# One block instead of six: meetings of all engines removed, first loads spread between stores, small constant transfers behind the inputs

## The chip, the cores and the metric

The kernel runs on one core of a Trainium2 chip. The time is device microseconds (us) of one execution, taken as the median of several runs. The engines named below are PE (matrix products), DVE, ACT and POOL (element-wise work; ACT also functions such as exp), and SP, which here issues nearly all DMA transfers. PE's clock has two levels, 1.2 and 2.4 GHz; the profile gives the granted level as a share of the upper one (0.50 or 1.00).

## What is computed

Two residual layers on x of shape (4, 1024, 256), 16 heads of 16, all in fp32. The reference, cut to its core:

```python
def attn0(x):                                   # layer 0
    q, k, v = (x @ w.T + b for each)            # heads split, then rotary embedding on q and k
    probs = softmax(rope(q) @ rope(k).T * Dh ** -0.5)
    return (probs @ v) @ out_w.T + out_b
def ffn(x):                                     # layer 1
    a = rmsnorm(x) * ln1_w;  q, k, v = a @ Wq.T, a @ Wk.T, a @ Wv.T
    attn = causal_softmax(q @ k.T / sqrt(Dh)) @ v
    mod = 0.1 * tanh((attn @ Wo.T) @ A)
    h = rmsnorm(x) * ln2_w
    gate = silu(h @ W_in.T + mod * (h @ A) @ B)
    return x + (gate * (h @ W_up.T)) @ W_down.T
x = x + layernorm(attn0(layernorm(x)))
x = x + layernorm(ffn(layernorm(x)))
```

## The kernel before

Tokens are worked in eight chunks of 512, written (b, h): batch b, half h. Six stages follow one another, each a `nc.Block()` of its own. All five engines meet at the end of a Block, and SP comes to that meeting only when the stores it issued in the stage have landed (it waits on the semaphores that they count up).

- `constants` (L125): SP loads the first batch of x in two halves; POOL sets small constants, clears the rows of the first q and k sets (`clear_rows`, L171), and issues 14 small DMAs (`set_ones` L181, `pick` L166, `mask` L168).
- `project_rope` (L219, tiles r_): layer norm, q, k and v products, rotary embedding, for all chunks; a loop over three batches and the last batch written out. ACT issues the weights' loads (L345), splits them into two parts for exact products (cast at L375; POOL makes the rest at L334). Per chunk DVE copies v out of PSUM (L424), and for each of four units (two of q, two of k) DVE forms two products with cosine and sine (L410, L412), POOL adds them (L326), ACT writes the first part into `parts[u]` (L361) and DVE the rest (L418). SP stores v (L216) and the four units (L300), 512 KB a unit, 1 MB v, to scratch tensors in DRAM. ACT waits for `parts_free[u]`, the landing of the store of the chunk before, before it writes `parts[u]` again.
- `attention` layer 0 (L501, tiles a_): 16 groups of four heads of one batch. For a group, first the "ring": PE computes scores (L788) into two PSUM buffers in turn, DVE takes row maxima (L714). Then the maxima are placed beside q by a DMA of SP (L635), and PE computes the scores again with the maximum subtracted (L810), ACT takes the exponential (L685), PE weighs v (L835) and turns the result (L823), DVE divides (L733), SP stores it (L641). The ring of a half of a group runs beside the exponentials of the half before; only the very first ring runs alone.
- `project_ffn` (L926, tiles f_): out projection (its transposes L1207 with ACT's copy L1081, products L1218), layer norms, q, k and v of the second layer with the same unit scheme (ACT's first part L1088, DVE's rest L1167, v copied at L1176, stores by SP).
- `attention` layer 1, causal, and `feed_forward` (L1356, tiles g_; its first products L1628).

What goes through SP's queue goes in order. A group's q and k are loaded by `load_qk` (L197) in three thirds, each two transfers of q of 128 KB and one of k of 256 KB into 16 partitions; its v by `load_v` (L208) in two transfers of 256 KB into 128 partitions. Groups 0 and 1 of an attention are loaded in the stage ahead of it:

```python
                for h in range(HALVES):
                    load_qk(p, sp, 0, h, p.qs[0], p.ks[0])
                    load_v(p, sp, 0, h)
                    store(B - 1, h)
                for u in range(UC):
                    wait_apart(p, sp, parts_free[u], 16 * (B * HALVES + 1))
```

so the loads of group 0 stand ahead of all stores of chunk (3, 0), and those of group 1 ahead of the stores of chunk (3, 1). `project_ffn` does the same.

Of the kernel before, what the change touches and what calls it, by code (L numbers as in the profile page):

```python
# [14 lines left out]

# [14 lines left out]
P = 128  # L30
# [53 lines left out]
def build(nc, a, out):  # L84
    with ExitStack() as ctx:
# [20 lines left out]
        p.v_in = [[p.sem(f"v_in{n}_{s}") for s in range(VSETS)] for n in range(2)]  # L106
        p.ones_in = p.sem("ones_in")
        p.waits_apart = p.sem("waits_apart")
        with ExitStack() as early:
            p.ident_bf = p.sb("ident_bf", [P, P], BF16, early)  # L110
            p.causal = p.sb("causal", [P, 2, P], BF16, early)
            constants(p)
            project_rope(p)
        with ExitStack() as lasting:
            inputs = ProjectionInputs(p, lasting)
            attention(p, 0, causal=False, behind=inputs)
            project_ffn(p, inputs)
        with ExitStack() as lasting:
            with ExitStack() as passing:
                weights = FfnWeights(p, lasting, passing)  # L120
                attention(p, 1, causal=True, behind=weights)
            feed_forward(p, weights)


def constants(p):  # L125
# [11 lines left out]
    zeroed, shaped = p.sem("const_zeroed"), p.sem("constants_shaped")  # L137
    p.masks_in = p.sem("masks_in")
    with nc.Block() as block:
        @block.sync  # L140
        def _(sp):
            for n in range(HALVES):
                load_x(sp, n)

        @block.gpsimd
        def _(pool):
            nc.gpsimd.memset(p.ident[:], 0.0).then_inc(zeroed, 1)
            nc.gpsimd.memset(p.ident_bf[:], 0.0).then_inc(zeroed, 1)
            nc.gpsimd.memset(p.causal[:], 0.0).then_inc(zeroed, 1)
            nc.gpsimd.memset(p.eps[:, 0:1], LN_EPS).then_inc(zeroed, 1)  # L150
            nc.gpsimd.memset(p.eps[:, 1:2], RMS_EPS).then_inc(zeroed, 1)
            nc.gpsimd.memset(p.ones[:], 1.0).then_inc(zeroed, 1)
            clear_rows(p, p.qs[0], p.ks[0], zeroed)
            pool.wait_ge(zeroed, 8)
            for m in (p.ident, p.ident_bf):
                nc.gpsimd.affine_select(out=m[:], in_=m[:], compare_op=ALU.not_equal, fill=1.0, base=0,
                                        pattern=[[-1, P]], channel_multiplier=1).then_inc(shaped, 1)
            for form, step in ((0, -1), (1, 1)):
                nc.gpsimd.affine_select(out=p.causal[:, form, :], in_=p.causal[:, form, :], compare_op=ALU.is_ge, fill=MASKED, base=0,
                                        pattern=[[step, P]], channel_multiplier=-step).then_inc(shaped, 1)  # L160
            pool.wait_ge(shaped, 4)
            set_ones(p, pool, p.ks[0], p.ones_in)
            for j in range(2):
                for half in range(2):
                    to, of = slice(j * HALF, (j + 1) * HALF), slice(half * HALF, (half + 1) * HALF)
                    pool.dma_start(p.pick[to, half, :], p.ident_bf[of, :]).then_inc(p.masks_in, 16)  # L166
                    for form in range(2):
                        pool.dma_start(p.masks[form][to, half, :], p.causal[of, form, :]).then_inc(p.masks_in, 16)  # L168
# [28 lines left out]
def load_qk(p, sp, layer, g, q, k):  # L197

    s = g % SLOTS
    base, rows = s % 2 * HALF, slice(g * GD, (g + 1) * GD)  # L200
    for j in range(len(Q_HALVES)):
        to = slice(base + j * HD, base + (j + 1) * HD)
        for c in range(HALVES):
            sp.dma_start(q[to, c, :, :].bitcast(F32), p.q_scr[layer][Q_HALVES[j], rows, c * CH:(c + 1) * CH].rearrange("(h d) t -> d h t", d=HD)).then_inc(p.qk_in[layer][s], 16)
        sp.dma_start(k[to, :, :].bitcast(F32), p.k_scr[layer][K_HALVES[j], rows, :].rearrange("(h d) t -> d h t", d=HD)).then_inc(p.qk_in[layer][s], 16)
# [13 lines left out]
def project_rope(p):  # L219
# [6 lines left out]
    with ExitStack() as ctx:  # L226
# [55 lines left out]
        with nc.Block() as block:  # L282
            @block.sync
            def _(sp):
                for u in range(UC):
                    sp.sem_inc(parts_free[u], 16)
                for h in range(HALVES):
                    sp.sem_inc(vout_free[h], 16)
                sp.wait_ge(w_in, 16 * len(NAMES))
                for n in range(HALVES, len(p.x_in)):  # L290
                    p.load_x(sp, n)

                def store(b, h):
                    wait_apart(p, sp, v_copied, chunk(b, h) + 2)
                    store_v(sp, p.v_scr[0], b, h, vout[h], vout_free[h])
                    for u in range(UC):
# [6 lines left out]
                with sp.Fori(0, B - 1) as b:  # L303
                    for h in range(HALVES):
                        store(b, h)
                for u in range(UC):
                    sp.wait_ge(parts_free[u], 16 * (HALVES + 1))
# [1389 lines left out]
```

## Time and profile before

| | us |
|---|---|
| runs | 2102.2, 2102.89, 2108.21 (median 2102.89) |
| profiled execution | 2104.61 |
| its span | 2102.8 |
| PE busy | 1821.0 (87%) |
| DVE busy | 1362.4 (65%) |
| ACT busy | 1079.8 (51%) |
| POOL busy | 312.4 (15%) |

The busy shares are averages over the stages: both attentions keep PE near full in their inner part, rope and project_ffn share the work among PE, DVE and ACT. A stage's hand-over to the next is seen in the timeline as a time in which no engine works. In the windows the columns behind the length are busy time (and count) of PE, its weight load, DVE, ACT and POOL, then the granted clock, the busy share of the DMA engines and GB/s. In a row of the timeline the number in brackets is the idle time ahead of the instruction and, behind the arrow, what ended it.

### The profile page before, as it was taken

Reading aid. Unit: us, or ns where it says so; the run is one execution under the profiler, and the core shown is the slowest. Engines: PE = TensorE matmul, PEld = TensorE weight load, DVE = VectorE, ACT = ScalarE, POOL = GpSimd, SP = SyncE. Lnnn points to the kernel's source line nnn. Section 1 sums busy time; section 2 is a strip of 40 time slices with the busy share of each in tenths; the row PEclk is TensorE's granted clock in tenths of the full one; section 3 lists DMA queues with packets and bytes.
Section 4 is the critical chain, followed back from the end, with each engine's and each line's share of the span. In section 5 each row is a group of like instructions: output and inputs, shape, how many; then the busy total and the mean of one; then the engine's idle time right before and its main releaser. Section 6 shows DMA issues by size and latency. Waiting matters only on the chain. (4 is left out here: it accounts for less than half of the span.)

```text
span 2102.8 us, 31421 instructions
## 1 busy us (share of the span) xinstructions
PE 1821.0 (87%) x11960; PEld 1048.1 (50%) x11960; DVE 1362.4 (65%) x1848; ACT 1079.8 (51%) x2034; POOL 312.4 (15%) x262
## 2 busy tenths in 40 slices
PE   3894888888888888888798499999999997999998
PEld 3772333333333333333555255555555554888887
DVE  4874888888888888880676367677777750333333
ACT  1220377777777777776233046566666663333332
POOL 5333000000000000000111363000000000433433
PEclk9996699999999999999899579999999995999999
DMA  4458533334444333000378756466364201112210
GB/s 163 190 166 197 62 47 49 46 46 67 61 59 62 46 49 47 16 17 18 128 262 251 169 100 93 67 92 84 55 92 64 45 22 43 41 40 57 63 40 21
DMA packets 174197, 170.21 MB, mean 81 GB/s; under 512 B 78776, under 2 KB 131592, under 8 KB 172024
## 3 DMA queue, kind: packets, MB, share of 16 engines
q1 hardware_dynamic: 169944, 160.61, 38.7%
q0 software_dynamic: 2192, 5.40, 1.0%
q10 hardware_dynamic: 1936, 2.50, 0.4%
q8 instruction: 83, 1.36, 0.3%
q14 instruction: 42, 0.34, 0.1%
HBM read 95.71 MB, written 71.30 MB: 79 GB/s over the span
## 5 line engine op out<-in xcount | busy, mean ns | idle before, releaser
L714 DVE TENSOR_REDUCE a_rmax<-a_ring 128x1 f32<-128x1024 f32 (+6 forms) x864 | 957.4, 1142 | 298.8 <-PE a_ring L788 167.7
L685 ACT ACTIVATE a_p<-a_s 128x512 f32<-128x512 f32 (+1 forms) x1632 | 843.4, 594 | 469.5 <-PE a_s L810 435.6
L835 PE MATMUL a_o_ps<-a_p,v 128*32 128x512 f32 (+3 forms) x3584 | 439.9, 570 | 0.0
L788 PE MATMUL a_ring<-k,q 62*128 62x512 f32 (+3 forms) x896 | 354.7, 474 | 53.4 <-PEq L282 26.3
L810 PE MATMUL a_s<-a_q,a_k 64*128 64x512 f32 (+1 forms) x1088 | 323.9, 396 | 29.4 <-ACT a_p L685 29.4
L810 PE MATMUL a_s<-q,k 64*128 64x512 f32 (+1 forms) x1088 | 322.7, 394 | 28.2 <-ACT a_p L685 28.2
L788 PE MATMUL a_ring<-a_k,a_q 62*128 62x512 f32 (+3 forms) x896 | 323.1, 435 | 25.4 <-DVE a_rmax L714 23.7
L810 PEld LDWEIGHTS a_s<-a_q,a_k 64*128 64x128 f32 x1088 | 170.3, 191 | 216.0 <-ACT a_p L685 161.9
L810 PEld LDWEIGHTS a_s<-q,k 64*128 64x128 f32 x1088 | 169.4, 190 | 205.7 <-ACT a_p L685 155.1
L788 PEld LDWEIGHTS a_ring<-k,q 62*128 62x128 f32 x896 | 162.0, 207 | 86.5 <-DVE a_rmax L714 56.0
L788 PEld LDWEIGHTS a_ring<-a_k,a_q 62*128 62x128 f32 x896 | 146.0, 184 | 36.7 <-DVE a_rmax L714 34.4
L762 PE MATMUL a_ring<-mask,pick 64*128 64x64 bf16 (+3 forms) x928 | 129.4, 222 | 27.1 <-PEq L992 27.1
L835 PEld LDWEIGHTS a_o_ps<-a_p,v 128*32 128x32 f32 x3584 | 74.7, 109 | 102.5 <-ACT a_p L685 58.0
L1541 DVE TENSOR_TENSOR g_product<-v,g_up_ps 128x512 f32<-128x512 f32 x64 | 43.9, 686 | 125.9 <-PE g_up_ps L1582 125.9
L1056 POOL MEMSET f_v<- 128x2048 f32 x2 | 3.5, 1804 | 777.7 <-POOLq L627 777.7
L1453 POOL TENSOR_TENSOR k<-g_product,q 128x512 fp32r<-128x512 f32 x64 | 82.5, 1289 | 87.4 <-ACT q L1482 87.1
L1445 POOL TENSOR_TENSOR g_zT_lo<-g_zT,g_zT_hi 128x1024 fp32r<-128x1024 f32 x8 | 19.2, 2394 | 477.1 <-ACT g_zT_hi L1469 477.1
L762 PEld LDWEIGHTS a_ring<-mask,pick 64*128 64x128 bf16 x928 | 54.9, 100 | 65.5 <-issue 51.4
L1475 ACT ACTIVATE v<-g_gate_ps 128x512 f32<-128x512 f32 x64 | 38.3, 598 | 80.7 <-PE g_gate_ps L1608 80.7
L361 ACT CAST r_parts<-r_tsum 128x512 fp32r<-128x512 f32 x32 | 19.9, 620 | 115.9 <-POOL r_tsum L326 106.0
L1621 PE MATMUL g_down_ps<-g_hi_down,q 128*128 128x256 f32 x256 | 72.6, 283 | 0.3 <-POOL k L1453 0.3
L1621 PE MATMUL g_down_ps<-g_hi_down,k 128*128 128x256 f32 x256 | 72.5, 283 | 0.0
(179 smaller groups left out, 2322.0 us busy)
## 6 DMA issues: line engine op xcount, KB each, us to landing
v<-v_scr SPq DMA_DIRECT2D x64, 256.0 KB, 12.6
q<-q_scr SPq DMA_DIRECT2D x96, 128.0 KB, 7.3
k<-k_scr SPq DMA_DIRECT2D x48, 256.0 KB, 9.2
a_q<-q_scr SPq DMA_DIRECT2D x96, 128.0 KB, 7.0
a_k<-k_scr SPq DMA_DIRECT2D x48, 256.0 KB, 9.2
v_scr<-r_v SPq DMA_DIRECT2D x8, 1024.0 KB, 4.0
q_scr<-r_parts SPq DMA_DIRECT2D x16, 512.0 KB, 2.8
k_scr<-r_parts SPq DMA_DIRECT2D x16, 512.0 KB, 2.9
```

What stands on the lines that cost most here:

```text
L361: nc.scalar.copy(parts[u][:, 0, :], t_sum[k][:]).then_inc(part_done[0], 1)
L685: nc.scalar.activation(probs[j % 2][:, h:h + heads, lo:hi], s_ps[n % SB][:, 0:heads * (hi - lo)].rearrange("p (n w) -> p n w", n=heads), A ...
L714: nc.vector.tensor_reduce(out, scores, AX.X, ALU.max).then_inc(ring_free, 1)
L762: last = nc.tensor.matmul(ps[:, :, cols], p.pick[rows, half, :], p.masks[form][rows, half, cols].unsqueeze(1).broadcast_to([HALF, ps.shape ...
L788: last = nc.tensor.matmul(ps[:, bank, at:at + hi - lo], q[rows, qt // CT, h + i, qt % CT * P:(qt % CT + 1) * P], k[rows, h + i, lo:hi], st ...
L810: last = nc.tensor.matmul(ps, k[rows, h + i, kt * P:(kt + 1) * P], q[rows, c, h + i, lo:hi], start=not diagonal, stop=not diagonal or i == ...
L835: last = nc.tensor.matmul(o_ps[h * VW:(h + 1) * VW, lo:CH], va[g % VSETS][:, kt, h, :], probs[j % 2][:, h, lo:CH], start=kt == 0, stop=kt ...
L1445: nc.gpsimd.tensor_tensor(zT[h][1][:], whole_zT[h], zT[h][0][:].bitcast(F32), ALU.subtract).then_inc(z_lo_done, 1)
L1453: nc.gpsimd.tensor_tensor(hidden[1][:, f, :], product[f % 2], hidden[0][:, f, :].bitcast(F32), ALU.subtract).then_inc(hidden_done, 1)
L1475: nc.scalar.activation(silu[f % 2], gate_ps[f % 2][:], ACT.Silu).then_inc(silu_done, 1)
L1541: nc.vector.tensor_tensor(product[f % 2], silu[f % 2], up_ps[f % 2][:], ALU.mult).then_inc(product_done, 1)
L1621: last = nc.tensor.matmul(down_ps[:, t, :], hidden[half][:, f, t * P:(t + 1) * P], weight[:, f, :], start=f == 0 and i == 0, stop=f == FC ...
```

## The change

All stages stand in one `nc.Block()`. A stage returns an `Ended` of three functions that the next stage calls on each engine where it needs them: `ring` and `pieces` (the PSUM buffers have been read; PE waits) and `buffers` (the stores of the stage have landed; ACT, POOL and SP wait, in project_ffn DVE too). SP's waits for the stores at the ends of the stages are gone from SP's own queue. Some tiles of the attentions and of the inputs of project_ffn now live longer, so that stages don't share their memory.

```diff
+        with nc.Block() as block:
...
+                constants(p, block)
+                rope = project_rope(p, block)
...
+                scores = attention(p, block, 0, causal=False, before=rope, behind=inputs)
+                projected = project_ffn(p, block, inputs, scores)
...
+                    scores = attention(p, block, 1, causal=True, before=projected, behind=weights)
+                feed_forward(p, block, weights, scores)
...
+Ended = namedtuple("Ended", "ring pieces buffers")
```

The three functions of rope and where attention calls them:

```diff
+        def ring(pe, j):
+            pe.wait_ge(*((sin_done, B * UB - 1 + AHEAD) if j else (lo_done, B * HALVES + 1)))
+
+        def pieces(pe):
+            pe.wait_ge(sin_done, B * UB + AHEAD)
+            pe.wait_ge(v_copied, B * HALVES + 1)
+
+        def buffers(eng):
+            eng.wait_ge(p.masks_in, 16 * 12)
+            for u in range(UC):
+                eng.wait_ge(parts_free[u], 16 * (B * HALVES + 1))
+            for h in range(HALVES):
+                eng.wait_ge(vout_free[h], 16 * (B + 1))
...
                 place_max(0, 0)
+            before.buffers(sp)
...
+            before.buffers(pool)
                 clear_rows(p, qs[1], ks[1], rows_clear)
...
+            before.buffers(act)
                 for g, c in halves:
...
+                        if i == lo == 0:
+                            if number >= 2:
                                 pe.wait_ge(ring_free, number - 1)
+                            else:
+                                before.ring(pe, number)
...
                 for _ in ring_work(0, -1, first_ring):
...
+            before.pieces(pe)
```

project_ffn and feed_forward wait in the same manner, and for their weights by `inputs.ready` and `w.ready`. In `constants` POOL makes the small tiles first and clears the rows last; the 14 small DMAs go to SP, behind its loads of x; the memsets of v's buffers (`vout`) go from POOL to DVE; PE waits for the first weight's rest (`lo_made` 1) ahead of v's products, for 3 and 5 ahead of q's and k's, where it waited for all five:

```diff
+    def place_constants(sp):
+        sp.wait_ge(p.rows_clear, 2)
+        set_ones(p, sp, p.ks[0], p.ones_in)
+        sp.wait_ge(shaped, 3)
...
+                sp.dma_start(p.pick[to, half, :], p.ident_bf[of, :]).then_inc(p.masks_in, 16)
...
+                    sp.dma_start(p.masks[form][to, half, :], p.causal[of, form, :]).then_inc(p.masks_in, 16)
...
                     p.load_x(sp, n)
+            p.place_constants(sp)
...
+            for h in range(2):
+                nc.vector.memset(vout[h][:], 1.0).then_inc(v_ones, 1)
                 dve.wait_ge(p.x_in[0], 16)
```

The loads of groups 0 and 1 are cut into eight pieces (three thirds and a v for each) and put behind the stores of units, from chunk (2, 0) on, in rope and in project_ffn alike:

```diff
+def load_ahead(p, sp, layer, n):
+
+    g, j = divmod(n, len(Q_HALVES) + 1)
+    if j < len(Q_HALVES):
+        load_part(p, sp, layer, g, p.qs[0], p.ks[0], j)
+    else:
+        load_v(p, sp, layer, g)
...
+                    if ahead is not None and u < UC - 1 and ahead + u < 2 * (len(Q_HALVES) + 1):
+                        load_ahead(p, sp, 0, ahead + u)
...
-                    load_qk(p, sp, 0, h, p.qs[0], p.ks[0])
-                    load_v(p, sp, 0, h)
-                    store(B - 1, h)
...
+            store(B - 2, 0, 0)
+            store(B - 2, 1, UC - 1)
+            store(B - 1, 0, 2 * (UC - 1))
+            store(B - 1, 1)
```

On SP, at the last batches of rope, stood before (v_scr, q_scr and k_scr are the scratch tensors; a row with the scratch tensor on the left is a store, on the right a load; r_parts and r_v are a chunk's results):

```order
L204 DMA q<-q_scr 16x4x512
L205 DMA k<-k_scr 16x4x1024
L204 DMA q<-q_scr 16x4x512 x2
L205 DMA k<-k_scr 16x4x1024
L204 DMA q<-q_scr 16x4x512 x2
L205 DMA k<-k_scr 16x4x1024
L211 DMA v<-v_scr 128x4x128 x2
L216 DMA v_scr<-r_v 128x2048 [waits r_v_copied]
L300 DMA q_scr<-r_parts 128x2x512 [waits r_part1_done] x2
L300 DMA k_scr<-r_parts 128x2x512 [waits r_part1_done] x2
L204 DMA q<-q_scr 16x4x512 x2
```

and stands now, from chunk (2, 0) on:

```order
L333 DMA q_scr<-r_parts 128x2x512 [waits r_part1_done]
L228 DMA q<-q_scr 16x4x512 x2
L229 DMA k<-k_scr 16x4x1024
L333 DMA q_scr<-r_parts 128x2x512 [waits r_part1_done]
L228 DMA q<-q_scr 16x4x512 x2
L229 DMA k<-k_scr 16x4x1024
L333 DMA k_scr<-r_parts 128x2x512 [waits r_part1_done]
L228 DMA q<-q_scr 16x4x512 x2
L229 DMA k<-k_scr 16x4x1024
L333 DMA k_scr<-r_parts 128x2x512 [waits r_part1_done]
L249 DMA v_scr<-r_v 128x2048 [waits r_v_copied]
```

A whole group stood in one piece ahead of a chunk's stores; now a third of a group stands behind each of three stores of a chunk, a batch earlier. Chunk (2, 1) has v of group 0 and two thirds of group 1 in these places, (3, 0) the last third and v of group 1, (3, 1) none.

On PE, from rope's last products (r_pair_ps) to the first ring (a_ring), stood before:

```order
L491 MATMUL r_pair_ps<-r_xnT_hi,r_w_lo 128x512
L282 UNCONDITIONAL_BRANCH
L754 UNCONDITIONAL_BRANCH [waits barrier_Pool_Activation_PE_DVE_SP_release]
L788 MATMUL a_ring<-k,q 128x512 [waits qk_in0_0,ones_in]
L788 MATMUL a_ring<-k,q 128x512 x3
```

and stands now:

```order
L523 MATMUL r_pair_ps<-r_xnT_hi,r_w_lo 128x512
L800 UNCONDITIONAL_BRANCH
L837 MATMUL a_ring<-k,q 128x512 [waits r_lo_done,qk_in0_0,ones_in]
L837 MATMUL a_ring<-k,q 128x512
L837 MATMUL a_ring<-k,q 128x512 [waits r_sin_done]
```

The wait for the meeting (barrier) is gone; the second ring buffer's tile waits for DVE's last read of rope's PSUM (r_sin_done). On ACT, at the start of rope, stood before:

```order
L347 DMA r_cos<-in_cos 128x1024
L347 DMA r_sin<-in_sin 128x1024
L351 ACT_TABLE_LOAD
L351 ACTIVATE r_sd<-r_mv,eps 128x4 [waits r_mv_done] x2
L375 CAST r_w_hi<-r_w 128x512 [waits r_w_in]
```

and stands now:

```order
L374 DMA r_cos<-in_cos 128x1024
L374 DMA r_sin<-in_sin 128x1024
L378 ACT_TABLE_LOAD [waits r_mv_done]
L378 ACTIVATE r_sd<-r_mv,eps 128x4 [waits constants_set]
L378 ACTIVATE r_sd<-r_mv,eps 128x4 [waits r_mv_done]
L403 CAST r_w_hi<-r_w 128x512 [waits r_w_in]
```

The load of ACT's function table moved behind the wait for the moments. At the first exponential of each attention it moved likewise behind the waits for the stores and the first scores.

## Rows read from the trace of the kernel before

**Rows 1.** Page, part 2: granted clock of PE in 40 slices of 52.6 us.

```profile
PEclk9996699999999999999899579999999995999999
```

**Rows 2.** Timeline of the start: start, length, engine, line, operation, tiles, count, idle ahead.

```profile
19.97 0.45 ACTq L345 DMA_DIRECT2D r_w<-in_w_v  x1
20.38 1.41 DVE L385 BATCH_NORM_STATS2 r_stats<-x_all 128x6 f32<-128x256 f32 x4 [20.38 <-PEq L139]
...
26.75 2.70 ACT L375 CAST r_w_hi<-r_w 128x512 fp32r<-128x512 f32 x5 [0.46 <-DMA r_w<-in_w_kr]
...
27.85 4.98 DVE L397 TENSOR_SCALAR r_xn<-x_all,r_mv,r_rstd 128x256 f32<-128x256 f32 x4
...
34.33 0.57 PE L479 MATMUL r_v_ps<-r_w_hi,r_xnT_hi 128*128 128x256 f32 x1 [4.59 <-DVE r_xnT_lo L403]
```

**Rows 3.** Timeline from rope to attention 0.

```profile
127.61 1.22 DVE L424 TENSOR_TENSOR r_v<-r_v_ps,r_vbias 128x1024 f32<-128x1024 f32 x1
...
144.73 1.22 DVE L424 TENSOR_TENSOR r_v<-r_v_ps,r_vbias 128x1024 f32<-128x1024 f32 x1
...
174.18 0.69 DVE L418 TENSOR_TENSOR r_parts<-r_tsum,r_parts 128x512 fp32r<-128x512 f32 x1 [0.34 <-ACT r_parts L361]
...
195.94 1.28 ACT L685 ACT_TABLE_LOAD   x1 [21.80 <-PEq L282]
...
197.35 2.35 DVE L714 TENSOR_REDUCE a_rmax<-a_ring 128x1 f32<-128x1024 f32 x2 [22.49 <-PE a_ring L788]
```

**Rows 4.** Waits between 140 and 200: us in total, times, longest.

```profile
ACT r_parts L361 <- DMA q_scr<-r_parts: 8.7, 2, 7.7
```

**Rows 5.** Timeline from project_ffn to attention 1.

```profile
1160.85 0.69 DVE L1167 TENSOR_TENSOR f_parts<-f_unit_ps,f_parts 128x512 fp32r<-128x512 f32 x1 [1.69 <-ACT f_parts L1088]
...
1187.63 0.69 DVE L714 TENSOR_REDUCE a_rmax<-a_ring 128x4 f32<-128x512 f32 x1 [26.09 <-PE a_ring L788]
```

**Rows 6.** Timeline from attention 0 to project_ffn.

```profile
990.44 0.37 SPq L641 DMA_DIRECT2D att_scr<-a_oout  x1
...
993.38 1.94 PE L1207 MATMUL f_attT_ps<-ident,f_att 128*128 128x128 f32 x8 [3.72 <-ACTq L1109]
995.36 1.01 ACT L1081 COPY f_attT<-f_attT_ps 128x1024 f32<-128x1024 f32 x1 [6.41 <-PE f_attT_ps L1207]
...
996.42 6.76 PE L1218 MATMUL f_row_ps<-f_w_out,f_attT 128*128 128x256 f32 x16 [1.10 <-ACT f_attT L1081]
...
1005.15 3.72 PE L1218 MATMUL f_row_ps<-f_w_out,f_attT 128*128 128x256 f32 x16 [1.10 <-ACT f_attT L1081]
```

**Rows 7.** Timeline from attention 1 to feed_forward.

```profile
1761.26 0.37 SPq L641 DMA_DIRECT2D att_scr<-a_oout  x1
...
1763.89 2.05 PE L1628 MATMUL g_t_ps<-g_a_rep,g_w_o 128*128 128x128 f32 x8 [3.42 <-PEq L627]
```

**Rows 8.** Windows (rope, its end, first ring): busy by engine, PEclk, DMA share, GB/s.

```profile
60.00:130.00 70.00, 62.16 (x326) 51.62 (x325) 57.66 (x110) 14.37 (x24) 25.57 (x16) 1.00 0.47 186
190.00:192.00 2.00, 0.00 (x0) 0.00 (x0) 0.00 (x0) 0.00 (x0) 0.00 (x0) 0.50 1.05 407
200.00:210.00 10.00, 9.26 (x17) 3.84 (x17) 9.32 (x8) 0.00 (x0) 7.74 (x8) 0.50 0.37 121
```

**Rows 9.** Windows of project_ffn, its end, first ring of attention 1.

```profile
1093.00:1111.00 18.00, 16.24 (x66) 10.64 (x65) 12.77 (x35) 6.62 (x13) 2.88 (x4) 1.00 0.76 265
1111.00:1129.00 18.00, 16.22 (x66) 10.62 (x65) 12.80 (x35) 6.62 (x13) 2.88 (x4) 1.00 0.62 232
1165.00:1168.00 3.00, 0.00 (x0) 0.00 (x0) 0.00 (x0) 0.00 (x0) 0.00 (x0) 0.50 1.00 110
1192.00:1217.00 25.00, 23.94 (x93) 14.41 (x93) 20.22 (x22) 0.00 (x0) 16.98 (x11) 0.50 0.72 118
```

**Rows 10.** DMA issues between 0 and 80: count, KB each, median us to landing.

```profile
x_all<-in_x SPq DMA_DIRECT2D x2, 512.0 KB, 4.5
...
r_w<-in_w_kr ACTq DMA_DIRECT2D x1, 256.0 KB, 4.7
```

More of the change, by code:

```diff
@@ L136, in constants @@
     p.load_x = load_x
-    zeroed, shaped = p.sem("const_zeroed"), p.sem("constants_shaped")
+    p.constants_set, p.ident_made, p.rows_clear = p.sem("constants_set"), p.sem("ident_made"), p.sem("rows_clear")
+    shaped = p.sem("constants_shaped")
     p.masks_in = p.sem("masks_in")
[L139 to L168, printed above, removed]
@@ L508, in attention @@
+        def buffers(eng):
+            eng.wait_ge(p.masks_in, 16 * 12)
+            for u in range(UC):
+                eng.wait_ge(parts_free[u], 16 * (B * HALVES + 1))
+            for h in range(HALVES):
+                eng.wait_ge(vout_free[h], 16 * (B + 1))
+        return Ended(ring, pieces, buffers)
+def attention(p, block, layer, causal, before, behind):
     nc = p.nc
@@ new lines, in ring_work, with side_by_side @@
+                        yield 0
+                        turn_max(*rest, number)
+                    else:
+                        yield 0
+                        turn_out(*rest, number)
+            def side_by_side(one, other):
+                had = [0, 0]
+                work = [one, other]
+                ahead = [next(one, None), next(other, None)]
+                while ahead != [None, None]:
+                    n = 0 if ahead[1] is None or (ahead[0] is not None and had[0] <= had[1]) else 1
+                    had[n] += ahead[n]
+                    ahead[n] = next(work[n], None)
@@ new lines, in _, with residual, step @@
+        @block.gpsimd
+        def _(pool):
+            def residual(b, h):
+                for t in range(CT):
+                    tile = chunk(b, h) * CT + t
+                    pool.wait_ge(yn_done, tile + 1 + CT * AHEAD)
+                    nc.gpsimd.tensor_tensor(tile_of(p.x_all, tile), tile_of(p.x_all, tile), yn[h][:, t, :], ALU.add).then_inc(x1_done, 1)
+            def step(b, h, norms, front):
+                if norms:
+                    residual(*norms)
+            before.buffers(pool)
+            for h in range(2):
+                nc.gpsimd.memset(vout[h][:], 1.0).then_inc(v_ones, 1)
+            residual(0, 0)
+            steps(pool, step)
@@ L1258 @@
+        return Ended(ring, pieces, buffers)
 class FfnWeights:
@@ L1353, in products, with feed_forward @@
         return ((hi, 0), (hi, 1), (lo, 0))
-def feed_forward(p, w):
+def feed_forward(p, block, w, before):
     nc = p.nc
```

1733 lines of the change are left out of this document (874 added, 859 removed).

## Prediction

> **What bounds the kernel now.** The page comes first: PE's granted clock is not level, it falls in the first slices of both attentions, at the hand-over to project_ffn and late in attention 1 [rows 1]. Its chain of waits ends in feed_forward and says nothing of the edited places, so I went there with the timeline: the start, and the hand-overs between stages. What the reader is to see is the same each time: the engines stand while SP finishes, then start together. At the start ACT issues its first weight load at 19.97, behind POOL's row of small constant transfers, and the first v product runs at 34.33 [rows 2]. From rope to attention 0 DVE's last work starts at 174.18 and its next, the first row maximum, at 197.35, after 22.49 idle; ACT waits 21.80 there [rows 3], and 8.7 us on stores shortly before [rows 4]. From project_ffn to attention 1 DVE's pair is 1160.85 and 1187.63 [rows 5]. At the other two hand-overs the last store of attention is issued at 990.44 and 1761.26, and PE's first product of the next stage follows at 993.38 and 1763.89 [rows 6, 7].
>
> What fills the two long gaps is DMA, not compute: no engine is busy, the DMA engines are, at two rates, 407 and 110 GB/s [rows 8, 9]. The low rate belongs to q and k of a group, which go into 16 partitions each, the high one to v and stores (128 partitions). A third of a group's q and k is 2 x 128 + 256 KB, 0.524 MB: 0.524/110 = 4.8 us. A group's v, as large, takes 1.3 us at 407 GB/s. A group is 3 x 4.8 + 1.3 = 15.6 us, two are 31. Before, they stand on SP's queue ahead of the last batch's stores, and the Block's end waits for those.
>
> **The change part by part.** The sum is made against the profiled execution, 2104.61 us (span 2102.8, 1.8 outside it), 1.7 above the median of 2102.89; the gain is then taken off the median.
>
> *Start.* The weights are issued at about 0.8 instead of 19.97, and then share the DMA engines with x. x's first two loads land 4.5 us after their issue when alone, the last of the five weights 4.7 us after its own [rows 10]: x is there between 0.8 + 4.5 = 5.3 and 0.8 + 9.2 = 10. From DVE's first moments to ACT's first cast of a weight it takes 26.75 - 20.38 = 6.4 us, 0.46 of it a wait for the weight [rows 2], so 5.9, with one table load within it as before (it moves from ahead of the wait for the moments to behind it). With x at 6, near the end for x alone since its loads are issued first, the casts start at 11.9 instead of 26.75; bounds 11.2 and 14, as only x's first half is needed to begin. From there to the first v product nothing is shorter: 34.33 - 26.75 = 7.6 us, set by DVE's normalising beside POOL's weight splits (4.98 us for four [rows 2]). First product at 19.5, gain 14.8, bounds 12.5 and 15.5. The two memsets of v's buffer (128x2048 each) move from POOL to DVE ahead of the moments: at the price of DVE's copy of half that size, 1.22 us [rows 3], they take 4 x 1.22 = 4.9 and end at 5.7, beside x's load: nothing, or 1 to 2 us if x is there earlier or a memset is dearer, which the bounds hold. The 14 small DMAs go down SP's queue behind x: 14 x 0.45 (the issue of a weight [rows 2]) = 6.3 us, before the first store is due: nothing.
>
> *Rope to attention 0.* DVE can begin its maxima when its last rope work ends, 174.18 + 0.69 = 174.9. ACT's 8.7 us on stores [rows 4] go too, if the loads no longer delay them; DVE stood only part of that behind ACT, I take 2 us (bounds 0 and 5): ring start 172.9 instead of 197.35, 24.4. Against it: ACT's table load, 1.28 us, which ran beside the first tiles (195.94 [rows 3]), comes behind the wait for the first scores, on the way to the first exponential. Are the loads free? A chunk's own transfers fill 0.47 of the DMA engines [rows 8], 8.1 us of a period of 144.73 - 127.61 = 17.1 [rows 3]. Chunk (2,0) adds three thirds: 8.1 + 14.3 = 22.4, 5.3 late at its end; (2,1) adds a v and two thirds, 18.9, 7.1 late; (3,0) a third and a v, 14.2, 4 late; (3,1) nothing. A store must land before ACT writes the same buffer a period later, and ACT does that about 4 us before the next store of it: some 10 us of lateness are free. So no stall, or 1 us. Gain 24.4 - 1.3 - 0.6 = 22.5, bounds 19 and 26.
>
> *Attention 0 to project_ffn.* PE's transposes go on after the division. ACT's first copy waits for the landing of the last store, which came at most 2.5 us behind its issue, since PE was let go by 993.38 [rows 6]; with 2.2, it copies at 992.6 instead of 995.36: gain 2.7.
>
> *Project_ffn to attention 1.* Here a chunk's own transfers fill 0.76 or 0.62 of 18 us [rows 9], 13.7 or 11.2. With the loads: (2,0) 13.7 + 14.3 = 28.0, 10 late; (2,1) 11.2 + 10.9 = 22.1, 14 late; (3,0) 11.2 + 6.1 = 17.3, 13 late. That is more than the buffers allow, so ACT's first part, and DVE and PE behind it, waits for stores in (2,1) and in the last batch. Before, DVE still waited 1.69 for ACT on its last part [rows 5], so part of this was paid already. I put DVE's end at 1168 instead of 1161.5, bounds 1161 and 1174. Ring start 1168 instead of 1187.63: 19.6, less the table load 18.3; bounds 12 and 25.
>
> *Attention 1 to feed_forward.* PE's first product at about 1761.4 instead of 1763.89 [rows 7]: 2.5.
>
> Sum 14.8 + 22.5 + 2.7 + 18.3 + 2.5 = 60.8; 2102.89 - 60.8 = 2042.
>
> The clock I leave as it is. Both first rings run at 0.50, the first with PE busy 9.26 of 10 us, and DVE waits for PE: 0.68 us in 10 [rows 8], and 4.8 in 25 in attention 1 [rows 9]. After the change PE still stands some 4 us between its last rope product and the third tile of maxima (DVE must finish rope first); at 993.38 PE came out of a pause of 3.72 us, and its 16 products took 6.76 us where the next 16 took 3.72 [rows 6].
>
> **The rivals.** (a) *The clock stays at its upper level over the hand-overs.* For it: the work ahead of the gaps runs at 1.00, and the pauses become short. Against it: 25 us of the ring of attention 1 show PE busy for 23.9 and still 0.50 [rows 9], so a busy PE alone did not bring the clock back. Price: 0.068 x 40 = 2.7 us in the first ring of attention 0 (32 tiles at 8 in 10 us); 4.8 in that of attention 1, and as much again, an estimate, in its first scores behind it; 6.76 - 3.72 = 3.0 in project_ffn. Sum 15, so 2027. The Trainium skill ("TensorE: Matmul & The Clock Gate", Part 1: The HAM clock gate) says that the throttled state is the default and that activity releases it; by that, a ring that PE enters warm and nearly full would stay warm, and the sum would be this one. (b) *Waits on landings take the meetings' place.* If the first ring still waits, for a buffer or a load, until the last stores have landed, the hand-over from rope gains 4 us less and that from project_ffn 12 less (SP's queue there, 13 us late, is through at about 1180): 2058. For it: ACT and POOL do wait for all stores as their stage begins, and SP after the first maxima. Against it: PE and DVE do not, and ACT's first work in attention lies a whole ring behind. (c) *Slower*: the loads between the stores pace both projections, ACT waiting for the store, DVE and PE for ACT. There are 12 thirds; to eat the 61 us a third has to cost 4.8 + 61/12 = 9.9 us, and beyond that the kernel is slower: at 10.6, 2111. Against it: they would have to run at half of the 110 GB/s. (d) *The change does not do what it says*: the waits that replace the meetings come to the same at every hand-over, and only the start gains: 2088.
>
> **How the numbers follow.** Forecast with its bounds (start -2.3/+0.7, rope -3.5/+3.5, project_ffn -6/+7): 2031 to 2054, chance 0.58. (a) 0.16, 2018 to 2031; (b) 0.16, 2054 to 2065; (d) 0.05; (c) 0.05, of which 0.03 beyond 0.3% and 0.02 within it. The range leaves out (c), (d) and a part of the flanks of (a) and (b): 2020 to 2060. 0.3%, 6 us, is about what a measurement of this kernel can tell from no change. Faster 0.95, same 0.02, slower 0.03.
>
> **What would show it.** The first v product at 18 to 21 (right), or over 24 (weights hold x up). ACT's waits on stores ahead of its first parts: near zero in rope, 5 to 8 us in project_ffn (right); over 20, (c). DVE's idle time ahead of the first maximum: under 2 us at both hand-overs (right), or over 5 with a DMA behind it (b). A table load directly ahead of the first exponential of both attentions. The granted clock in the two first rings: 0.50 (right) or 1.00 (a). Late in attention 1 the clock falls [rows 1]; were that to come earlier or not at all, the total would move by some us with no part in the sum. That would be the first thing to make the number wrong with the steps right.

## The result and the profile after

The changed kernel takes 2035.95 us (median of four runs, 2033.12 to 2041.43) against 2105.34 (2102.2 to 2108.21), a ratio of 0.9676 with a 95% interval of 0.966 to 0.9692: by the medians 69 us less. The profiled execution is the one of 2035.95, with a span of 2034.1. The page, PE's busy time and the granted clock in 40 slices:

```profile
PE 1818.4 (89%) x11944; PEld 1045.5 (51%) x11960; DVE 1366.4 (67%) x1850; ACT 1080.1 (53%) x2034; POOL 301.6 (15%) x246
...
PEclk9995999999999999999899699999999986999999
```

PE's busy time is as before; the span shrank around it. The clock [rows 1] still falls in the slice of attention 0's first ring, but in one slice, not two.

The start, from the timeline (it answers to [rows 2]):

```profile
0.74 0.51 ACTq L372 DMA_DIRECT2D r_w<-in_w_v  x1
...
5.76 1.40 DVE L413 BATCH_NORM_STATS2 r_stats<-x_all 128x6 f32<-128x256 f32 x4 [0.25 <-DMA x_all<-in_x]
...
7.77 1.28 ACT L378 ACT_TABLE_LOAD   x1 [7.77 <-DVE r_mv L416]
...
10.32 2.68 ACT L403 CAST r_w_hi<-r_w 128x512 fp32r<-128x512 f32 x5
...
12.64 4.98 DVE L425 TENSOR_SCALAR r_xn<-x_all,r_mv,r_rstd 128x256 f32<-128x256 f32 x4
...
19.04 0.55 PE L510 MATMUL r_v_ps<-r_w_hi,r_xnT_hi 128*128 128x256 f32 x1 [4.48 <-DVE r_xnT_lo L431]
```

The weights are issued at 0.74, x is there at 5.76, and the first v product comes at 19.04 instead of 34.33. The table load stands behind the first moments and lies beside the second chunk's.

From rope to attention 0 (to [rows 3]):

```profile
159.63 0.69 DVE L446 TENSOR_TENSOR r_parts<-r_tsum,r_parts 128x512 fp32r<-128x512 f32 x1 [1.86 <-ACT r_parts L388]
160.24 2.35 DVE L760 TENSOR_REDUCE rmax<-a_ring 128x1 f32<-128x1024 f32 x2
...
163.47 3.51 POOL L193 MEMSET a_q<- 128x4096 f32 x1 [4.57 <-DMA k_scr<-r_parts]
...
201.26 1.28 ACT L730 ACT_TABLE_LOAD   x1 [41.66 <-PE a_s L859]
202.56 3.60 ACT L730 ACTIVATE a_p<-a_s 128x512 f32<-128x512 f32 x7
```

DVE goes from its last rope part to the first maximum with no gap. POOL, which waits for all stores, goes on at 163.5, 3 us behind. ACT's table load stands directly ahead of the first exponential.

From attention 0 to project_ffn (to [rows 6]), from project_ffn to attention 1 (to [rows 5]), and from attention 1 to feed_forward (to [rows 7]):

```profile
953.29 0.37 SPq L684 DMA_DIRECT2D att_scr<-oout  x1
...
953.50 1.06 PE L1271 MATMUL f_attT_ps<-ident,f_att 128*128 128x128 f32 x8 [1.00 <-DVE oout L779]
955.32 1.01 ACT L1142 COPY f_attT<-f_attT_ps 128x1024 f32<-128x1024 f32 x1 [3.52 <-DMA att_scr<-oout]
...
956.39 6.75 PE L1282 MATMUL f_row_ps<-f_w_out,f_attT 128*128 128x256 f32 x16 [1.82 <-ACT f_attT L1142]
```

```profile
1117.41 0.59 ACT L1149 CAST f_parts<-f_unit_ps 128x512 fp32r<-128x512 f32 x1 [3.03 <-DMA q_scr<-f_parts]
...
1122.09 0.69 DVE L1229 TENSOR_TENSOR f_parts<-f_unit_ps,f_parts 128x512 fp32r<-128x512 f32 x1 [0.56 <-ACT f_parts L1149]
1122.69 5.01 DVE L760 TENSOR_REDUCE rmax<-a_ring 128x4 f32<-128x512 f32 x5
...
1133.10 3.51 POOL L193 MEMSET a_q<- 128x4096 f32 x1 [35.56 <-DMA k_scr<-f_parts]
```

```profile
1693.82 0.37 SPq L684 DMA_DIRECT2D att_scr<-oout  x1
...
1693.94 2.05 PE L1719 MATMUL g_t_ps<-g_a_rep,g_w_o 128*128 128x128 f32 x8 [0.90 <-DVE oout L779]
```

PE's transposes follow the division at once; ACT's copy waits for the store's landing. At the second place DVE again has no gap, while POOL's wait for the stores ends at 1133.1, 10 us behind the first maximum. At the third PE goes on 0.12 us behind the store's issue.

By milestones (us from the span's start), with the lead that each stretch adds:

| up to | before | after | lead | added |
|---|---|---|---|---|
| first v product | 34.33 | 19.04 | 15.29 | 15.29 |
| first maximum, attention 0 | 197.35 | 160.24 | 37.11 | 21.82 |
| first exponential, attention 0 | 238.31 | 202.56 | 35.75 | -1.36 |
| last division, attention 0 | 989.99 | 952.84 | 37.15 | 1.40 |
| first row result, project_ffn | 1003.22 | 963.37 | 39.85 | 2.70 |
| first maximum, attention 1 | 1187.63 | 1122.69 | 64.94 | 25.09 |
| first exponential, attention 1 | 1217.00 | 1150.89 | 66.11 | 1.17 |
| last store, attention 1 | 1761.26 | 1693.82 | 67.44 | 1.33 |
| first product, feed_forward | 1763.89 | 1693.94 | 69.95 | 2.51 |
| end of span | 2102.8 | 2034.1 | 68.7 | -1.25 |

### The profile page after: what moved, and what is told of

It is laid out like the page before. It is cut to its first block, busy times and chain, and to the rows that moved or that the text cites. A ratio compares the mean times of both kernels' runs of the same rounds, so it can differ in the third digit from the quotient of the medians.

```text
span 2034.1 us, 31380 instructions
## 1 busy us (share of the span) xinstructions
PE 1818.4 (89%) x11944; PEld 1045.5 (51%) x11960; DVE 1366.4 (67%) x1850; ACT 1080.1 (53%) x2034; POOL 301.6 (15%) x246
## 3 DMA queue, kind: packets, MB, share of 16 engines
q8 instruction: 83, 1.36, 0.3%
## 4 chain that ended last, share of the span: by engine, by line
PE 49%; issue 25%; DVE 10%; ACT 6%; DMA 4%; POOL 4%; SPq 1%; ACTq 0%; DVEq 0%; POOLq 0%
PE a_o_ps L884 13%; PE a_s L859 11%; ACT a_p L730 6%; DVE rmax L760 5%; PE g_up_ps L1671 5%; PE g_down_ps L1710 4%; PE g_gate_ps L1671 4%; PE r_pair_ps L523 3%; PE a_ring L837 2%; PE f_row_ps L1282 2%; PE r_v_ps L510 1%; PE a_ring L872 1%; DMA g_whole<-in_w_gate 1%; DMA k_scr<-f_parts 1%; PE g_t_ps L1680 1%
## 5 line engine op out<-in xcount | busy, mean ns | idle before, releaser
L760 DVE TENSOR_REDUCE rmax<-a_ring 128x1 f32<-128x1024 f32 (+6 forms) x864 | 957.6, 1142 | 247.4 <-PE a_ring L808 127.5
L837 PE MATMUL a_ring<-k,q 62*128 62x512 f32 (+3 forms) x896 | 350.3, 470 | 32.2 <-DVE rmax L760 30.7
L859 PE MATMUL a_s<-a_q,a_k 64*128 64x512 f32 (+1 forms) x1088 | 324.0, 396 | 29.4 <-ACT a_p L730 29.4
L777 DVE RECIPROCAL rden<-a_ring 128x16 f32<-128x16 f32 x64 | 16.1, 251 | 84.9 <-PE a_ring L872 84.9
L1710 PE MATMUL g_down_ps<-g_lo_down,q 128*128 128x256 f32 x256 | 72.8, 285 | 0.0
```

Source lines behind the costliest of these rows:

```text
L760: nc.vector.tensor_reduce(out, scores, AX.X, ALU.max).then_inc(ring_free, 1)
L837: last = nc.tensor.matmul(ps[:, bank, at:at + hi - lo], q[rows, qt // CT, h + i, qt % CT * P:(qt % CT + 1) * P], k[rows, h + i, lo:hi], st ...
L859: last = nc.tensor.matmul(ps, k[rows, h + i, kt * P:(kt + 1) * P], q[rows, c, h + i, lo:hi], start=not diagonal, stop=not diagonal or i == ...
L1710: last = nc.tensor.matmul(down_ps[:, t, :], hidden[half][:, f, t * P:(t + 1) * P], weight[:, f, :], start=f == 0 and i == 0, stop=f == FC ...
```

## The experiments

All are edits of the changed kernel. Ratios are to the kernel before on the same chip, with their 95% intervals; the changed kernel's is 0.9676.

**Two parts of the change, taken apart: meetings and spread loads (e1, e2, e3).** e1 puts whole groups back ahead of the last batch's stores:

```diff
-            store(B - 2, 0, 0)
-            store(B - 2, 1, UC - 1)
-            store(B - 1, 0, 2 * (UC - 1))
-            store(B - 1, 1)
+            for h in range(HALVES):
+                load_qk(p, sp, 0, h, p.qs[0], p.ks[0])
+                load_v(p, sp, 0, h)
+                store(B - 1, h)
```

(and the like in project_ffn). e2 makes PE wait for all landings ahead of both first rings:

```diff
+            before.buffers(pe)
             for _ in ring_work(0, -1, first_ring):
```

e3 has both.

> The changed kernel (2036 us) with the loads of groups 0 and 1 put back as whole groups ahead of the last batch's stores, in rope and in project_ffn; the meetings stay removed. Theory A (the meeting was the cost, the place of the loads hardly matters once nobody waits for the last stores): ACT's waits on stores come back as they were before (8.7 us in rope), DVE's end moves by 0 to 2 us in each projection, 2034 to 2041. Theory B (the spreading carries a good part of the gain, since the last batch's stores or the ring are held up): both first maxima come 10 to 20 us later, 2056 to 2076.

> The changed kernel with PE waiting ahead of both first rings until all stores of the stage before have landed (rival (b) of the prediction, made real). By the trace of the changed kernel the stores have landed at 163.5 and 1133.1 (POOL goes on there), while the first maxima run at 160.2 and 1122.7. Theory A: first maximum 4.6 later in attention 0 and 12 later in attention 1, +16.6, 2052. Theory B (the first ring is hidden by something else, or the stores land sooner when PE stands): under +6, 2042 or less.

> Both of these edits: whole groups ahead of the last stores, and PE waits for all landings. Theory A (the two parts only work together through the landing: the spread loads shorten what a waiting engine would wait for): the stores land some 20 us after DVE's end at both places as before the change, +43, 2079, well over the sum of the two single edits (+17 to +22). Theory B (they are independent): the sum of the two, 2052 to 2060.

Measured: e1 2048.86 (0.9747, 0.9721 to 0.9772), e2 2051.75 (0.9757, 0.9731 to 0.9783), e3 2082.76 (0.9909, 0.988 to 0.9939). e2 and e3 came about as theory A had them (2052, 2079). In e2 the first ring of attention 0 waits 8 us on a store, and DVE's gap ahead of attention 1 is 10.95:

```profile
163.30 2.04 PE L837 MATMUL a_ring<-k,q 62*128 62x512 f32 x4 [8.01 <-DMA k_scr<-r_parts]
...
1137.40 0.69 DVE L760 TENSOR_REDUCE rmax<-a_ring 128x4 f32<-128x512 f32 x1 [10.95 <-PE a_ring L837]
```

e3 leaves only the start and the two short hand-overs of the gain, and DVE's gaps ahead of both first maxima are back at 22.30 and 25.35 us:

```profile
182.81 2.36 DVE L760 TENSOR_REDUCE rmax<-a_ring 128x1 f32<-128x1024 f32 x2 [22.30 <-PE a_ring L837]
...
1169.68 0.69 DVE L760 TENSOR_REDUCE rmax<-a_ring 128x4 f32<-128x512 f32 x1 [25.35 <-PE a_ring L837]
```

Put side by side: with the wait, spreading is worth 31 us (e3 to e2); without it, 13 to 15 (e1 to the changed kernel, by times and by ratios). So theory B of e3, that the parts add up, falls. But the time of e1 lies between its two theories, and its trace shows a third thing. Timeline of e1 at attention 1, on DVE, SP and PE:

```profile
1116.56 1.81 DVE L760 TENSOR_REDUCE rmax<-a_ring 128x4 f32<-128x512 f32 x2
...
1145.52 0.28 DVE L769 SCALAR_TENSOR_TENSOR negmax<-a_ring,negmax 16x128 fp32r<-16x128 f32 x1
...
1155.98 0.43 SPq L229 DMA_DIRECT2D a_k<-k_scr  x1
1156.45 1.21 SPq L678 DMA_DIRECT2D q<-negmax  x2
...
1169.52 0.79 PE L859 MATMUL a_s<-q,k 64*128 64x512 f32 x1 [10.94 <-DMA q<-negmax]
```

Its first maximum is not late at all, 1116.56, earlier than in the changed kernel. The time is lost behind it. DVE has the maxima of half (0, 1) ready at 1145.8, but SP waits for the late stores, then for POOL's clearing, then issues the loads of group 2, and only then those maxima (q<-negmax, 1156.45); PE waits 10.94 us for them. In the changed kernel SP is through with the same loads 2.9 us before it places them, and PE has no such wait:

```profile
1147.57 0.43 SPq L229 DMA_DIRECT2D a_k<-k_scr  x1
1150.96 1.21 SPq L678 DMA_DIRECT2D q<-negmax  x2
```

Rival (b) of the prediction names SP's wait for the stores, but neither it nor the forecast counts what stands behind that wait on SP's queue.

**That wait alone (e8, e11).** On SP's queue in attention the maxima of half (0, 1) go ahead of the waits and loads:

```diff
             place_max(0, 0)
+            place_max(0, 1)
             before.buffers(sp)
```

(and the loads of group 3 behind the first result's store; the two moves were not tried apart). e8 does it on e1, e11 on the changed kernel.

> The kernel of e1 (whole groups ahead of the last stores, no meetings; 2048.9) with one edit on SP's queue in attention: the maxima of half (0, 1) are placed ahead of the wait for the stores and the loads of group 2 (those of group 3 go behind the first result's store). In the trace of e1 both first maxima are no later than in the changed kernel (159.9 and 1116.6 against 160.2 and 1122.7), but in attention 1 PE waits 10.9 us for the placed maxima of half (0, 1), which SP issues at 1156.5 behind six loads. Theory A (that wait is where e1 loses, and spreading the loads pays there alone): the 10.9 us and more go, 2031 to 2037. Theory B (e1 loses by something else in attention 1, such as the bandwidth its late stores take): 2045 to 2049.

> The changed kernel, its loads spread, with the maxima of half (0, 1) placed first as in e8. Theory A (spreading does nothing once SP's queue lets the maxima through, and costs 1 to 3 us of stalls in the projections): as fast as the changed kernel within 2 us, and 3 to 7 us behind e8. Theory B (early landing is worth something of its own): as fast as e8 or faster.

Measured: e8 2030.96 (0.9633, 0.9605 to 0.9661), e11 2032.01 (0.9657, 0.9643 to 0.967). SP in e8: the four placements of both halves come first, the loads behind them:

```profile
1131.13 16.09 SPq L678 DMA_DIRECT2D q<-negmax  x4
1148.95 1.43 SPq L201 DMA_DIRECT2D a_k<-ones  x2
```

e1's loss is gone, and 1.1% of the time with it (0.9747 to 0.9633): theory A of e8. That is more than the wait of 10.94: between the first exponential and the third last store of attention 1 the two profiles differ by 13.2 us (517.1 and 503.9), and behind that by 4.4 (43.8 and 39.4), where the clock fell at another moment. What spreading the loads bought, beyond a meeting that nobody holds any more, was in the main this one wait. Between e8 and e11, and between e11 and the changed kernel, the intervals overlap; e11's theories aren't told apart by the times. In the traces the spread loads cost a little in project_ffn: from the v copy of chunk (3, 0) to the first maximum 22.8 us in e1, e8 and e10, all with whole groups, and 24.1 to 26.6 in the runs with spread ones.

**What the loads cost project_ffn at all (e9).** The loads of groups 0 and 1 of attention 1 are left out, and their semaphores counted up instead:

```diff
-                        load_ahead(p, sp, 1, groups + i)
+                        skip(groups + i)
```

> The changed kernel without the loads of groups 0 and 1 of attention 1 (left out: attention 1 then works on what its buffers hold); it shows what these loads cost project_ffn at all, the step the prediction put at 6.5 us on DVE's end. From the copy of v of chunk (3, 0) to the first maximum it takes 24.3 us in the changed kernel, 22.8 with whole groups (e1), 23.0 to DVE's end in the kernel before. Theory A (a third in a queue with stores costs less than alone, and the stalls it makes are mostly beside other work): 21 to 22 without loads, so the loads cost 2 to 3 us. Theory B (the loads cost what was predicted, and the kernel before had already paid it): 16 to 18.

Timeline of DVE in e9:

```profile
1097.71 1.19 DVE L1245 COPY f_v<-f_row_ps 128x1024 f32<-128x1024 f32 x1
...
1119.27 3.77 DVE L760 TENSOR_REDUCE rmax<-a_ring 128x4 f32<-128x512 f32 x4
```

1119.27 - 1097.71 = 21.6 us against 24.3: theory A. The loads cost 2.7 us in all, where the prediction had put at 6.5 what spreading them adds. The total, 2023.94 (0.9613, 0.9587 to 0.9639, from two executions, 2019.18 and 2028.71), is lower by more than that. In the profile of the faster one most of the rest lies at the end of attention 1, where the clock did not fall; windows of the last 20 us of attention 1 in e9 and in the changed kernel:

```profile
1657.70:1667.70 10.00, 8.66 (x48) 3.55 (x47) 0.68 (x2) 7.36 (x15) 0.00 (x0) 1.00 0.06 15
1667.70:1677.70 10.00, 8.46 (x72) 4.46 (x72) 0.26 (x1) 5.57 (x12) 0.00 (x0) 1.00 0.00 0
```

```profile
1673.40:1683.40 10.00, 10.00 (x40) 4.47 (x39) 0.00 (x0) 4.24 (x10) 0.00 (x0) 0.50 0.00 0
1683.40:1693.40 10.00, 8.94 (x52) 4.60 (x44) 0.29 (x2) 2.47 (x5) 0.00 (x0) 0.50 0.00 0
```

That fall came at other moments in other runs (e10's profile has it some 10 us earlier). From the third last to the last store of attention 1 the profiles of before, the changed kernel, e5 and e8 take 39.3 to 39.4 us, those of the other runs 43.8 to 44.3, that of e9 27.6. So some 5 us of any single time here are its doing, and medians that lie closer than that tell little.

**The start (e4, e5).** e4: POOL issues the 14 small DMAs as before, and ACT issues the weights behind them. e5: POOL issues them, ACT does not wait.

```diff
         clear_rows(p, p.qs[0], p.ks[0], p.rows_clear)
+        place_constants(pool)
+        pool.sem_inc(p.placed, 1)
...
+            act.wait_ge(p.placed, 1)      # e4 only
```

> The changed kernel with its start undone: POOL issues the 14 small DMAs itself, and ACT issues the weights only behind them, at about 18. Theory A: the first v product, 19.04 in the changed kernel, comes 14.5 us later and nothing gives it back, 2050. Theory B (x's later batches or the tables bound the first chunks, so the start is partly hidden): under +8, 2044.

> The changed kernel with the 14 small DMAs put back on POOL's queue, the weights' issue left free of them. Theory A (only the meeting behind POOL's queue was the cost of the start, the place of the small transfers is not): POOL starts its weight splits at about 18 instead of 11.0 and the first rest is there at 19.3, when PE wants it (19.04); the other splits stay ahead of PE. 0 to +1.5 us, 2036 to 2038. Theory B (the splits set the first chunk): all five splits end 7 us later and the first chunk with them, +7, 2043. The trace of e4, in which the weights themselves waited, put the first v copy 12 us later and the total 12.5.

Measured: e4 2048.5 (0.9735, 0.9709 to 0.976), e5 2038.07 (0.9683, 0.9664 to 0.9701). In e4 the first v copy comes at 36.36 instead of 24.41, the first maximum of attention 0 at 170.62 instead of 160.24, and the total is 12.5 higher: within the us or two by which runs differ there, the start reaches the end. In e5 it comes at 26.59, and by the last chunk (145.90, where the runs that don't delay the start have 144.7 to 146.2) the difference is gone. The small transfers were in the way only because a meeting stood behind them; their new place is worth nothing that shows.

**The function table (e6, e10).** One small exponential ahead of ACT's waits:

```diff
+            nc.scalar.activation(p.early[:], p.eps[:, 0:1], ACT.Exp)
             before.buffers(act)
```

e6 on the changed kernel, e10 on e8.

> The changed kernel with one small exponential of ACT (128x1) ahead of its waits at the start of each attention, so that the function table is loaded while ACT stands. Theory A (the table load is on the way to the first exponential, as the prediction said): the first exponential 1.28 us sooner in both attentions, -2.6 us, 2033.4. Theory B (PE or the maxima set the first scores' pace, the load is hidden by the next wait): no change of the end, though the row moves.

> The kernel of e8 (whole groups, maxima of half (0, 1) placed first) with the early function table of e6. In e6 the first maximum to the first exponential took 41.04 us against 42.32 in attention 0, but 27.98 against 28.20 in attention 1. Theory A (the 1.28 us of attention 0 reach the end): 1.3 to 1.5 below e8. Theory B (given back in the group behind): no difference to e8.

Measured: e6 2037.8 (0.966, 0.964 to 0.968), e10 2030.82 (0.9645, 0.9631 to 0.9658). In e6's trace the stretch from the first maximum to the first exponential shrinks by the 1.28 us in attention 0 and by 0.2 in attention 1. The times can't resolve so little, but the trace of attention 0 can. ACT's first exponentials, before, changed and e6:

```profile
246.81 2.08 ACT L685 ACTIVATE a_p<-a_s 128x512 f32<-128x512 f32 x4 [2.47 <-PE a_s L810]
```

```profile
209.68 2.08 ACT L730 ACTIVATE a_p<-a_s 128x512 f32<-128x512 f32 x4 [2.46 <-PE a_s L859]
```

```profile
208.90 2.06 ACT L731 ACTIVATE a_p<-a_s 128x512 f32<-128x512 f32 x4 [2.47 <-PE a_s L861]
```

This is the ninth exponential, which waits for PE in all three. It comes 49.46, 49.44 and 49.45 us behind the first maximum. In the changed kernel seven exponentials run in a row (202.56, 3.60 us), as their scores stood ready; before, and in e6, ACT waited 1.2 to 1.3 us for PE between the third and the fourth. So the table load delays the first exponential and nothing behind the eighth: theory B of both runs. e10 is below the changed kernel with intervals that don't touch, by what e8 brought.

**The clock in the first rings (e7, e12).** Products that nobody reads, while PE waits for DVE:

```diff
+                if i == 1:
+                    before.pieces(pe)
+                    fill(14)
+                elif i > 1:
+                    fill(1)
```

> The changed kernel with products of PE that nobody reads: 14 behind the second tile of each first ring, one behind each later tile, 4 behind the first transposes of project_ffn; each 512 (256) columns, 0.30 us at the upper clock, 0.59 at the lower. Theory A (the clock falls because PE has too little to do while it waits for DVE; more work holds it): the granted clock stays 1.00 through both first rings and the first products of project_ffn; 2.8 + 3 in attention 0, 3 in project_ffn, 4.8 + 4.6 in attention 1 come back, 2018. Theory B (the clock falls whatever PE does there): 0.50 remains, each filler costs 0.5 us beyond DVE's slack, +15 in each ring, 2066.

> As e7, but the filler products are of 128 rows (v of group 0 on itself, 128x128 by 512, 0.40 us at the upper clock), 10 behind the second tile and one behind each later one; none in project_ffn. In e7 the granted clock fell to 0.50 in both rings although PE was busy 10.00 of 10 us. Theory A (what PE computes decides, a ring's tiles of 62 rows do not hold the clock, and products of 128 rows do): 1.00 in the rings, from the first maximum to the first exponential 39 us instead of 42.3 and 25 instead of 28.2, and 2 to 5 us more behind them, 2028. Theory B (it falls at this place whatever PE does): 0.50, the fillers cost 0.4 us a tile beyond the slack, +12 in each ring, 2060.

Measured: e7 2042.96 (0.9703, 0.9686 to 0.9721), e12 2064.23 (0.9816, 0.9792 to 0.984). Windows of both first rings (PE's busy time first, the granted clock third from the end), e7 and then e12:

```profile
172.00:182.00 10.00, 10.00 (x24) 6.26 (x23) 8.82 (x10) 0.00 (x0) 6.72 (x9) 0.50 0.21 73
1138.00:1148.00 10.00, 10.00 (x37) 7.02 (x35) 6.52 (x8) 0.00 (x0) 2.95 (x5) 0.50 0.86 113
```

```profile
172.00:182.00 10.00, 10.00 (x25) 3.30 (x23) 7.12 (x6) 0.00 (x0) 6.67 (x9) 1.00 0.28 91
1148.00:1158.00 10.00, 10.00 (x41) 4.35 (x40) 5.48 (x7) 0.00 (x0) 6.24 (x6) 1.00 0.21 43
```

In e7, whose fillers use 62 rows as the ring's tiles do, PE is busy 10.00 of 10 us and the clock is 0.50 all the same: its theory A falls. Its theory B has the clock right and the price wrong: +0.7 us in the first ring, +11.8 in the second. In e12, with fillers of 128 rows, the clock is 1.00 through both rings. So the fall is not tied to the place. What makes the difference is open: the fillers of e12 differ from those of e7 in rows, in type (plain fp32, two instructions each) and in the time that they take. And a filler was far dearer than expected; timeline of e12, two instructions of 1.12 us together per filler, where 0.40 was assumed:

```profile
165.48 0.30 PEld L918 LDWEIGHTS a_o_ps<-v 128*128 128x128 f32 x2 [0.37 <-issue]
165.48 1.12 PE L918 MATMUL a_o_ps<-v 128*128 128x512 f32 x2
165.59 1.23 DVE L760 TENSOR_REDUCE rmax<-a_ring 128x1 f32<-128x1024 f32 x1 [4.19 <-PE a_ring L837]
```

DVE now waits for PE at 1.00 as it did at 0.50, and the rings take 60.0 and 47.7 us instead of 42.3 and 28.2. Behind the first ring the upper clock does give something back: from the first exponential to the last division of attention 0, 747.3 instead of 750.3 (749.7 to 751.5 in the other runs). In project_ffn, where e7 has fillers too, the first 16 products ran at the upper clock (3.72 us), but so they did in seven runs without fillers, so this shows nothing. A cheaper filler of 128 rows wasn't tried; whether holding the clock can pay stays open.

The Trainium skill ("TensorE: Matmul & The Clock Gate", Part 1: The HAM clock gate) says that activity releases the throttle. If PE's busy time in the profile is taken for its activity, e12 agrees (1.00 at 10.00 of 10 us busy) and e7 does not (0.50 at 10.00 of 10).

## Why the prediction came out as it did

The forecast was 2042, the measured time 2035.95. In the profiles the gain is 68.7 us where the sum had 60.8. Nearly all of the difference is one step, project_ffn to attention 1; two others came out in part by luck. By its steps:

- *Start*: 14.8 forecast, 15.3 measured, and e4 shows that it reaches the end. x was there at 5.76, near the end that was taken. The parts came out less well than the sum: the first cast ran at 10.32 instead of 11.9, and from there to the first v product it took 8.7 us instead of 7.6.
- *Rope to attention 0*: 22.5 forecast (24.4 less the table load and a stall), 21.9 measured up to the last division, and here two errors cancel. The first is DVE's end, which was to come 2 us sooner. The maximum came only 21.8 sooner, so with the lead of 15.29 DVE's end stands for 175.6, 0.7 later than before. ACT's waits on stores are gone, as forecast, but that shortened the last chunk by only about half a us: 14.1 from its v copy to the maximum, where the kernel before took 14.6 to DVE's end (174.87) and e1, which has these waits, 14.7. And one chunk of the changed kernel took 18.5 us (112.14 to 130.66) instead of 17.1; the granted clock was 0.56 between 110 and 113. The v copies of the last chunk, before and changed:

```profile
160.23 1.22 DVE L424 TENSOR_TENSOR r_v<-r_v_ps,r_vbias 128x1024 f32<-128x1024 f32 x1
```

```profile
146.16 1.22 DVE L452 TENSOR_TENSOR r_v<-r_v_ps,r_vbias 128x1024 f32<-128x1024 f32 x1
```

  The second error is the table load. It took 1.36 off the lead at the first exponential, as forecast, but ACT had made that up by the ninth (49.44 us behind the first maximum, 49.46 before). The term of 1.3 should have been nothing, here and in attention 1, where the eighth exponential comes 4.97 us behind the first instead of 6.33.
- *Attention 0 to project_ffn*: 2.7 and 2.7; ACT's copy comes 2.03 us behind the store's issue (953.29 to 955.32), where 2.2 was taken. *Attention 1 to feed_forward*: 2.5 and 2.5.
- *Project_ffn to attention 1*: 18.3 forecast, 26.3 measured up to the first exponential, beyond the step's own bounds (12 to 25). Here the step that failed is "I put DVE's end at 1168 instead of 1161.5": with the lead of 39.85 that it had by then, DVE's end at 1122.78 stands for 1162.6. The stalls themselves were there as forecast, 5 to 8 us, but the kernel before had paid as much already. ACT's waits on stores (in total, times, longest), in the kernel before over 1129:1165 and in the changed one over 1090:1125:

```profile
ACT f_parts L1088 <- DMA q_scr<-f_parts: 6.7, 2, 6.1
...
ACT f_parts L1088 <- DMA k_scr<-f_parts: 3.9, 2, 2.2
```

```profile
ACT f_parts L1149 <- DMA k_scr<-f_parts: 5.1, 4, 2.2
...
ACT f_parts L1149 <- DMA q_scr<-f_parts: 3.0, 1, 3.0
```

10.6 us before, 8.1 after. The prediction read one row of the last part and called it "part of this"; the view of waits over the whole batch would have given all of it. The price of a third was too high as well: windows of the changed kernel with all its loads among stores, and of the first ring of attention 0:

```profile
1064.70:1128.00 63.30, 53.50 (x209) 32.40 (x208) 37.65 (x88) 18.87 (x37) 5.86 (x8) 0.99 1.04 305
...
165.00:175.00 10.00, 9.26 (x17) 3.97 (x16) 9.30 (x9) 0.00 (x0) 9.63 (x8) 0.50 0.28 84
```

63.3 us at 305 GB/s are 19.3 MB. Six thirds and two v make 4.2 of it. If the rest went at 407 GB/s it needed 37.1 us, two v 2.6, so 23.6 are left for six thirds: by this estimate 3.9 each, not 4.8. The lateness was put together from prices of transfers that ran alone. The remaining 2.5 us of this term came from the ring: its first tiles ran at the upper clock, and it took 28.2 us with the table load in it, 29.4 before without.

- *The rivals*: (a), the clock, came true in parts: in attention 0's first ring 0.50 stayed, as the second window shows, the ring of attention 1 began at 1.00 (and was at 0.50 from 1128 on), and at the first products of project_ffn the clock fell in the profiled run (6.75 us for 16) but held in e1, e4, e5, e6, e8, e10 and e11, where the first row result came 7.5 us behind the division instead of 10.5. (b) did not come about; e2 made it and cost 15.8, against the 16 it was priced at. (c) and (d) did not come about. What none of them held was SP's queue in attention 1: in the changed kernel it is 2.9 us ahead, and e1 shows the 10.9 us that were at stake.

## What to carry to other kernels

When a meeting goes, look for the next wait on the engine that used to be late, not on those that used to stand: here SP, whose queue held a small transfer behind large ones. Two edits that shorten one wait don't add up: with PE waiting for the stores, spreading the loads is worth 31 us, without that 13 to 15, and with the maxima placed first nothing that the times show. A delay of one engine need not travel: ACT's table load moved ahead of its first exponential, and ACT had caught up eight exponentials later. And before a stall is charged to a change, count the stalls that are there already over the whole stretch, in the view of waits.

## What the hardware showed that was not expected

- PE busy 10.00 of 10 us at a granted clock of 0.50 (e7), and at 1.00 with other products in the same place (e12).
- Products of two fp32 operands, 128 rows by 512 columns, at the upper clock: two instructions each, 1.12 us for one by itself and 0.88 in a row of them (19 instructions in 8.32 us, e12). Four of the ring's products of the same columns, whose tiles are declared as fp32r, take 1.19 together, 0.30 each.
- ACT's table load takes 1.28 us and moves with the waits of the instruction ahead of which it stands. The Trainium skill ("ScalarE: Activation LUTs", What ACT_TABLE_LOAD costs) gives about 1.28 us for the load and 1.38 for a drain, 2.66 in all for a switch to a different set. The rows here agree on the load and show no drain: in project_ffn it starts at 965.07, right behind a copy that ends at 965.05, and the next function runs at 966.60, 0.25 us behind its end.
- The landing of the same store behind attention 0's last division took 2.0 us in the changed kernel (953.29 to 955.32) and 3.9 in e7 (951.90 to 955.83); no run shows why.
